# The edge stage of a graph network: straight-line code, two layers folded into one weight, and the gate moved to the raw attributes

## What was changed

All loops of the edge stage are written out, so that every index is a constant; the copies of indices into small buffers and the one-element multiplies ahead of the indirect DMAs are gone, and `places` holds the places of all edges. `ew2 @ lew` is computed once on the chip; `eb1`, `eb2 @ lew` and `leb` come in through two more rows of the transposed attributes, a one and the gate. The gate is multiplied into the raw attributes in the preparation. The embedding gains a second matmul of two rows for each column of edges, and the second layer and its eviction are gone. VectorE adds the embedding straight from PSUM, one step earlier than before.

```diff
 # load_and_prepare
-                pol = e["attr"][:, :].rearrange("p (c f) -> p c f", f=17)[:, :, 0]
-                dve.tensor_scalar(e["gate"][:, :], pol, 0.0, 1.0, ALU.max, ALU.min).then_inc(split, 1)
-                dve.wait_ge(split, 5 * len(names) + 1)
-                dve.tensor_scalar(e["gate"][:, :], e["gate"][:, :], 0.01, None, ALU.add)
+                fields = e["attr"][:, :].rearrange("p (c f) -> p c f", f=17)
+                dve.tensor_scalar(e["gate"][:, :], fields[:, :, 0], 0.0, 1.0, ALU.max, ALU.min).then_inc(gated, 1)
+                dve.wait_ge(gated, 1)
+                dve.tensor_scalar(fields[:, :, 0], e["gate"][:, :], 0.01, None, ALU.add).then_inc(gated, 1)
+                dve.wait_ge(gated, 2)
+                dve.tensor_tensor(fields[:, :, 1:17], fields[:, :, 1:17],
+                                  fields[:, :, 0:1].to_broadcast([P, EC, RAW]), ALU.mult)
 # messages, GpSimd
-                def copy_entries(i, c):
...
-                    anchor_on_pool(pool, tick, 1)
...
+                for b in xg:
+                    pool.memset(b[:, :, :], 0.0).then_inc(cleared, 1)
...
+                def gather(k):
+                    wait(pool, hs_ready, k - 5)
+                    for u in range(G):
+                        n = G * k + u
+                        pool.indirect_dma_start(
+                            out=xg[k % 6][:, u, :], out_offset=None, in_=x,
+                            in_offset=bass.IndirectOffsetOnAxis(ap=e["xrow"][:, n:n + 1], axis=0),
+                            bounds_check=N - 1, oob_is_err=False).then_inc(gathered[k % 6], 16)
+
+                def scatter(k):
                     pool.wait_ge(placed, k + 1)
...
-                run_steps(pool, K, U, [(2, copy_entries), (0, gather), (2, scatter)])
+                in_order(K, [(0, gather), (2, scatter)])
 # messages, TensorE
-                def second(i, c):
...
+                def embed(k):
                     pe.wait_ge(e1_ready, k + 1)
-                    pe.matmul(e2_ps[:, :], e["ew2"][:, :], e1_t[c % 2][:, :], start=True, stop=True).then_inc(e2_done, 1)
...
+                    pe.wait_ge(joined_ready, 2)
+                    wait(pe, summed, k - 1)
                     for u in range(G):
+                        to = emb_ps[k % 2][:, u // 2, u % 2 * D:(u % 2 + 1) * D]
+                        pe.matmul(to, e1_t[k % 3][:, u * P:(u + 1) * P], joined[:, :], start=True, stop=False)
+                        last = pe.matmul(to, raw_t[k % 4][0:2, u * P:(u + 1) * P], offsets[:, :], start=False, stop=True)
                     last.then_inc(emb_done, 1)
...
+                pe.matmul(e1_ps[:, 0:D], ew2_t[:, :], e["lew"][:, :], start=True, stop=True)
+                pe.matmul(psum[0:2, 2, 0:D], e["eb2"][:, :], e["lew"][:, :], start=True, stop=True).then_inc(joined_done, 1)
+                pe.wait_ge(joined_ready, 2)
+                in_order(K, [(1, turn), (1, count_earlier_lanes(0)), (1, count_the_rest(0)),
+                             (1, count_earlier_lanes(1)), (2, first), (1, count_the_rest(1)),
+                             (1, count_earlier_lanes(2)), (1, count_the_rest(2)),
+                             (1, count_earlier_lanes(3)), (4, embed), (1, count_the_rest(3))])
 # messages, VectorE
-                    wait(dve, scattered[c % 2], 16 * G * (3 * i + c // 2))
                     dve.wait_ge(ranked, G * (k + 1))
...
-                    dve.tensor_copy(anchor[:, :], eps[:, :])
...
+                    dve.tensor_tensor(emb[k % 3][:, :, :].rearrange("p g d -> p (g d)"),
+                                      emb_ps[k % 2].rearrange("p b n -> p (b n)"),
+                                      hs[k % 3][:, :, :].rearrange("p g d -> p (g d)"), ALU.add).then_inc(summed, 1)
...
-                def scale(i, c):
...
+                in_order(K, [(1, read_rank(0)), (5, add), (1, read_rank(1)), (1, read_rank(2)),
+                             (2, take_stats), (3, invert), (1, read_rank(3)), (0, one_hot), (3, factors),
+                             (2, aggregate), (1, place)])
```

More of the change, by code:

```diff
@@ L56, in run_steps, with in_order @@
     outside(range(first + rounds * unroll, max(lag + items for lag, _, items in stages)))
+def in_order(count, stages):
+    deepest = max(lag for lag, _ in stages)
+    for s in range(count + deepest):
+        for lag, body in stages:
+            if 0 <= s - lag < count:
+                body(s - lag)
 class Phase(ExitStack):
@@ L133, in program @@
         rest = keep("rest", [P, P], BF16)
-        banks = [whole.enter_context(nc.psum_tensor(f"bank{n}", [P, 512], F32)) for n in range(8)]
+        psum = whole.enter_context(nc.psum_tensor("psum", [P, 8, 512], F32))
+        banks = [psum[:, n, :] for n in range(8)]
         counted = banks[7]
@@ L158, in program @@
                 xrow=ek("xrow_of_src", [P, EC], I32),
-                ew1=ek("ew1_sb", [RAW, P], F32), ew2=ek("ew2_sb", [P, P], F32),
-                lew=ek("lew_sb", [P, D], F32), eb1=ek("eb1_sb", [P, 1], F32),
-                eb2=ek("eb2_sb", [P, 1], F32), leb=ek("leb_wide", [P, D], F32))
+                ew1=ek("ew1_sb", [RAW + 2, P], F32), ew2=ek("ew2_sb", [P, P], F32),
+                lew=ek("lew_sb", [P, D], F32),
+                eb2=ek("eb2_sb", [P, 2], F32), leb=ek("leb_sb", [2, D], F32))
             load_and_prepare(nc, setup, e, iota, ident, ones16, eps, w_sb, bias3, lng_sb, lnb_sb, wide,
@@ L216, in load_and_prepare @@
         numbered = sem("numbered")
+        gated = sem("gated")
         sets = [(w_sb[n][:, :, :], a[n].rearrange("(c p) n -> p c n", p=P)) for n in ("w1", "w2", "wt0", "wt1")]
-        sets += [(e["ew1"][:, :], a["ew1"]), (e["ew2"][:, :], a["ew2"]), (e["lew"][:, :], a["lew"]),
+        sets += [(e["ew1"][2:RAW + 2, :], a["ew1"]), (e["ew2"][:, :], a["ew2"]), (e["lew"][:, :], a["lew"]),
                  (lng_sb[:, :], a["ln_g"].rearrange("(c p) -> p c", p=P)),
                  (lnb_sb[:, :], a["ln_b"].rearrange("(c p) -> p c", p=P)),
-                 (e["eb1"][:, :], a["eb1"].rearrange("(p c) -> p c", c=1)),
-                 (e["eb2"][:, :], a["eb2"].rearrange("(p c) -> p c", c=1)),
-                 (e["leb"][:, :], a["leb"].partition_broadcast(P))]
+                 (e["ew1"][1:2, :], a["eb1"].partition_broadcast(1)),
+                 (e["eb2"][:, 1:2], a["eb2"].rearrange("(p c) -> p c", c=1)),
+                 (e["leb"][0:1, :], a["leb"].partition_broadcast(1))]
         sets += [(wide[n][:, j * D:(j + 1) * D], a[n].partition_broadcast(P))
@@ L262, in _ @@
             def _(act):
-                act.wait_ge(raw_cleared, len(names))
+                act.wait_ge(raw_cleared, len(names) + 3)
                 for n in names:
@@ L274, in _ @@
                     pool.memset(raw[n][:, :], 0.0).then_inc(raw_cleared, 1)
+                pool.memset(e["ew1"][0:2, :], 0.0).then_inc(raw_cleared, 1)
+                pool.memset(e["eb2"][:, 0:1], 0.0).then_inc(raw_cleared, 1)
+                pool.memset(e["leb"][:, :], 0.0).then_inc(raw_cleared, 1)
                 pool.memset(e["ends"]["dst"][:, :], NO_NODE).then_inc(padded, 1)
@@ L401, in _, with messages @@
                 dve.tensor_copy(row_of[:, :], both[:, :, 1])
-def messages(nc, dims, e, iota, ident, eps, slots, x, msg_rows, banks, counted):
+def messages(nc, dims, e, iota, ident, eps, slots, x, msg_rows, psum):
     N, EC, NT = dims["N"], dims["EC"], dims["NT"]
     G = 4
-    U = 6
     K = EC // G
+    W = 18
     own = Phase(nc)
@@ L420, in sem @@
             return own.sem(name)
-        PADDED = G * 17 + P
+        PADDED = (G - 1) * W + P
         hot = [[sb(f"hot_dst{n}_{u}", [P, NT], BF16) for u in range(G)] for n in range(2)]
@@ L424, in messages @@
         picked = [sb(f"picked_dst{n}", [P, NT], BF16) for n in range(2)]
-        place_now = [sb(f"place_now_dst{n}", [P, G], I32) for n in range(2)]
-        entry_now = [sb(f"entry_now_dst{n}", [P, G * 2], I32) for n in range(2)]
+        places = sb("places_dst", [P, EC], I32)
         attr_now = [sb(f"attr_now{n}", [P, PADDED], F32) for n in range(2)]
-        row_now = [sb(f"row_now{n}", [P, G], I32) for n in range(6)]
         xg = [sb(f"xg{n}", [P, G, D], F32) for n in range(6)]
[L430 to L435, removed]
+        raw_t = [sb(f"raw_t{n}", [W, G * P], F32) for n in range(4)]
+        e1_t = [sb(f"e1_t{n}", [P, G * P], F32) for n in range(3)]
         stats = [sb(f"e_stats{n}", [P, G, 6], F32) for n in range(2)]
@@ L443, in messages @@
         msg = [sb(f"msg{n}", [P, G, D], F32) for n in range(2)]
-        raw_ps, e1_ps, e2_ps = banks[0:3]
-        emb_ps = [banks[3:5], banks[5:7]]
+        ew2_t = sb("ew2_t", [P, P], F32)
+        joined = sb("ew2_lew", [P, D], F32)
+        offsets = sb("emb_offsets", [2, D], F32)
+        raw_ps, e1_ps = psum[:, 0, :], psum[:, 1, :]
+        emb_ps = [psum[:, 3:5, :], psum[:, 5:7, :]]
+        counted = psum[:, 7, :]
         zero = sb("zero_dst", [P, NT], BF16)
@@ L453, in messages @@
         placed = sem("placed_dst")
```

(166 more changed lines are left out.)

40 lines of the change are left out of this document (7 added, 33 removed).

## The computation

```python
h = relu(layernorm(x))
polarity = clip(edge_attr[:, 0:1], 0, 1)
raw      = edge_attr[:, 1:]                    # 16 fields
e        = relu(raw @ ew1 + eb1) @ ew2 + eb2   # 16 -> 128 -> 128
gated    = e * (polarity + 0.01)
edge_emb = gated @ lew + leb                   # 128 -> 256
msg      = relu(h[src] + edge_emb)
aggr     = segment_sum(msg, dst)
# then: dense layers with a layer norm, and two layers of neighbour means
```

## The kernel as it stood

| what | value |
|---|---|
| median of 3 runs | 3285.78 us (3284.54 to 3285.98) |
| span of the profiled execution | 3281.0 us |
| edge stage in it | about 40 to 603 us |
| in 60 to 300 us, of 240 us: GpSimd busy | 184.49 us |
| TensorE busy | 169.01 us |
| VectorE busy | 167.23 us |
| ScalarE busy | 102.58 us |
| granted TensorE clock there | 0.79 |
| granted clock over the whole span | 0.944 |

### Profiler output for the unedited kernel

How to read it: one execution, slowest core, us unless ns; L and a number is a source line. 1 busy time by engine, 2 the same in 40 slices (tenths; PEclk the granted TensorE clock), 3 DMA queues, 4 the chain that set the end, 5 groups by cost and what they waited for, 6 DMA issues and landing times. The chain is left out here.

```text
span 3281.0 us, 74224 instructions
## 1 busy us (share of the span) xinstructions
PE 2882.6 (88%) x15684; PEld 2288.5 (70%) x15684; DVE 2596.0 (79%) x9105; ACT 2379.8 (73%) x5401; POOL 2254.3 (69%) x3396
## 2 busy tenths in 40 slices
PE   3767666499999999999998699999996899999997
PEld 1333333288888888888887588888885777777775
DVE  4767777578888888888887488888886788889888
ACT  1434444378888888888888388888886677777777
POOL 4777777576666666666663577777774777777774
PEclk9777877699999999999999799999998999999999
DMA  3222222334444444454444366666664688888886
GB/s 89 78 84 95 92 90 90 111 118 159 158 159 162 160 158 158 158 163 160 157 157 137 117 191 193 192 192 191 192 191 134 207 251 250 250 249 255 252 247 203
DMA packets 315743, 545.49 MB, mean 166 GB/s; under 512 B 80575, under 2 KB 83560, under 8 KB 315523
## 3 DMA queue, kind: packets, MB, share of 16 engines
q1 hardware_dynamic: 233696, 438.90, 40.9%
q0 software_dynamic: 78400, 103.22, 11.7%
q10 hardware_dynamic: 3554, 2.45, 0.3%
HBM read 389.78 MB, written 231.70 MB: 189 GB/s over the span
## 5 line engine op out<-in xcount | busy, mean ns | idle before, releaser
L1397 POOL DMA_INDIRECT C_nb<-rows,C_rows_now x392 | 429.1, 1095 | 145.9 <-issue 138.6
L1037 POOL DMA_INDIRECT mb<-rows,rows_now x392 | 407.5, 1040 | 175.9 <-issue 175.0
L1397 POOL DMA_INDIRECT B_nb<-rows,B_rows_now x392 | 401.8, 1025 | 157.7 <-issue 157.4
L1441 PE MATMUL bank<-wt_sb,C_ht 128*128 128x256 f32 x1568 | 395.6, 382 | 0.0
L1078 PE MATMUL bank<-w_sb,ht 128*128 128x256 f32 x1568 | 394.6, 381 | 0.0
L1441 PE MATMUL bank<-wt_sb,B_ht 128*128 128x256 f32 x1568 | 392.8, 380 | 0.0
L1098 PE MATMUL bank<-w_sb,r 128*128 128x256 f32 x1568 | 371.1, 380 | 3.0 <-ACT r L1159 3.0
L1098 PEld LDWEIGHTS bank<-w_sb,r 128*128 128x128 f32 x1568 | 283.0, 190 | 33.9 <-ACT r L1159 3.5
L1441 PEld LDWEIGHTS bank<-wt_sb,C_ht 128*128 128x128 f32 x1568 | 269.3, 192 | 46.3 <-issue 0.6
L1078 PEld LDWEIGHTS bank<-w_sb,ht 128*128 128x128 f32 x1568 | 268.4, 191 | 45.9 <-issue 0.3
L1441 PEld LDWEIGHTS bank<-wt_sb,B_ht 128*128 128x128 f32 x1568 | 267.3, 190 | 45.5
(11 more groups left out here) (211 smaller groups left out, 8260.0 us busy)
## 6 DMA issues: line engine op xcount, KB each, us to landing
xb<-in_x_dram SPq DMA_DIRECT2D x195, 256.0 KB
x_rows<-x1b SPq DMA_DIRECT2D x195, 256.0 KB
rows<-h2b SPq DMA_DIRECT2D x195, 256.0 KB
B_hb<-rows SPq DMA_DIRECT2D x195, 256.0 KB
rows<-B_y SPq DMA_DIRECT2D x195, 256.0 KB
C_hb<-rows SPq DMA_DIRECT2D x195, 256.0 KB
C_xb<-x_rows SPq DMA_DIRECT2D x195, 256.0 KB, 3.6
out_dram<-C_res SPq DMA_DIRECT2D x195, 256.0 KB
```

The source lines that it names most:

```text
L1037: pool.indirect_dma_start(out=mb[c % 8][:, j, :], out_offset=None, in_=msg_rows, in_offset=bass.IndirectOffsetOnAxis(ap=rows_now[c % 8][:, ...
L1397: pool.indirect_dma_start(out=nb[c % 6][:, j, :], out_offset=None, in_=table, in_offset=bass.IndirectOffsetOnAxis(ap=rows_now[c % 6][:, j: ...
L1441: last = pe.matmul(part, ht[c % 2][:, f, j, :], w[:, f, :], start=False, stop=(f == 1))
```

## Expected

GpSimd's eight indirect DMAs were taken to bound each edge step: 49 steps from 11.5 to 10.5 us, 3.5 given back, floor 3242 us. Allowing for the ring, steps of 10.5 to 11.0 save 24 to 47: 3257 us, 3240 to 3293.

## Measured

Slower: a run takes 7.1% more time than it did.

The changed kernel took 3517.61 us (median of 4, 3516.16 to 3518.41) against 3285.88 us before: 7% slower, ratio 1.0705 with a 95% interval of 1.069 to 1.072. The span of the profiled execution is 3514.4 us.

The account below looks back on a forecast made before the run.

Parts of the forecast that it names:

- the price of the offset matmuls: Edge stage, TensorE: eight two-row matmuls, with as many columns as the embedding, were given its 2.5 us per step.
- the ring between TensorE and VectorE: Edge stage: rank, count, next rank; 10.1 us in the step before, forecast about 11.7 at mixed clock, 10 to 10.5 at full.
- 0.7 us saved by the second layer: Edge stage: removing this 1.92 us ahead of a count saves perhaps 0.7, as most of it hid behind VectorE.
- a clock nearer full: Edge stage: TensorE pauses less without long place waits, so its clock rises from 0.79 and a step takes 10.5 to 11.0 us.
- the floor of a step: Edge stage, GpSimd: eight indirect DMAs at 1.31 us each (1.00 busy, 0.31 idle) need 10.5 us.
- the rest of its 11.5 us: Edge stage, GpSimd: the other microsecond of a step goes to index copies, one-element multiplies and loop bookkeeping.
- VectorE's waits for the scatters: Edge stage: VectorE stood 90.9 us in 34 waits for the place buffer; the change removes them.
- The multiply in the preparation: Preparation, VectorE: one added multiply over 3,136 columns of the attributes costs about 3.5 us.
- My way to the other side: Edge stage: clock stays 0.79, the ring at 11.7 us limits, time near 3300 us; slower by over 0.2% given 0.14.

## Afterwards

### Why the prediction was wrong

**The main cause.** The change puts a two-row matmul behind each 128-row matmul of the embedding. In the embedding TensorE then changes its row extent (the number of rows over which a matmul sums) eight times in a step, each weight load behind a change starts only after an idle 0.65 us, and the whole stage of edges stays at the 1.2 GHz level. A step went from 11.5 to 16.4 us; 49 x 4.9 us is 240 us, and the stage is 231 us longer, the kernel 232. Shown by one edit: with the same offset matmuls over 128 rows, 126 of them zeros, the kernel took 3237.9 us where the change takes 3517.6. With 64 rows it took 3503.3 us, with 96 rows 3234.9 (one run each).

**The step that failed: the price of the offset matmuls.** I gave them the embedding's 2.5 us, because they have as many columns, and so 5 us to the whole block. It took 9.4 us. This block stands in the ring between TensorE and VectorE (count, rank, next count), which I had put at 10.1 us before, with 0.7 us saved by the second layer. With 9.4 us in place of the embedding's 2.5 the same sum gives 10.1 - 0.7 - 2.5 + 9.4 = 16.3 us, and 16.4 were measured. The price by columns held for matmuls of one row extent in a run: the same 16 instructions over 128 rows took 3.5 us at the full clock, and eight two-row ones grouped behind the 128-row ones took 1.9 us. What I left out is the change of extent. At the lower clock a pair of instructions takes 1.15 us with it and 0.85 us without, so eight changes cost 2.4 us of a step, 118 us in all. Of the 9.4 us, then, some 3.5 are the work at the full clock, 2.4 the changes, and the other 3.5 about what the lower clock adds.

The trace before had the sign, and I read past it. This is its timeline of TensorE's weight loads, in the very step that I had priced:

```profile
313.62 0.50 PEld L540 LDWEIGHTS bank<-raw_t,ew_sb 16*128 16x128 f32 x2 [0.64 <-issue]
...
315.93 0.66 PEld L546 LDWEIGHTS bank<-e_t,ew_sb 128*128 128x128 f32 x2 [0.18 <-issue]
```

Both loads stand behind a 128-row count. That of the 16-row first layer waits 0.64 us for nothing visible, that of the 128-row second layer 0.18 us. The Trainium skill, TensorEngine Tiling (Array Packing), section Key Properties, names such a cost: "Changing tiling mode (not just tile) drains the TensorE"; the same page lists modes of 32, 64 and 128 rows under Available Configurations. The runs agree with that as far as they go: two or 64 rows among 128-row matmuls have the gap, 96 rows don't. That the gap is this drain, no run shows.

**The second failed step: a clock nearer full.** I argued that TensorE would pause less and so be granted more. In the changed kernel it was busy 716 of 789 us and stayed at the lower level; with 64-row offsets the record says 0.54 while TensorE is busy 227 of 250 us. With the offsets over 128 or 96 rows it was granted 0.82 to 0.87 at some 200 busy us of 240 to 250, and without the offset matmuls 0.71 to 0.77 at some 176. Busy time by the profile therefore doesn't foretell the clock. Nor did the gain need a clock nearer full: without the offset matmuls, at 0.71 to 0.77, below the 0.79 of before, the kernel still took 3235.9 us. That the low clock comes with the eight changes is shown; by what way, and how the chip decides, is not. The two also add to each other: a gap is 0.33 us at the full clock and 0.65 at the lower one.

**What held.** GpSimd's eight DMAs of 1.31 us were the floor of a step, and I put the rest of its 11.5 us down to the index copies, the one-element multiplies and the loop's bookkeeping. With those gone and the offsets over 128 rows the step read is 10.5 us and the kernel takes 3238 us, where I had put the floor at 3242; how the microsecond is shared among the three was not measured. VectorE's waits for the scatters, also gone, were no part of it: before, GpSimd stood idle ahead of its DMAs for its own issue alone (73.4 and 53.2 us). The multiply in the preparation took 3.43 us, forecast 3.5. My way to the other side, the ring as the limit at an unchanged clock and 3300 us, had the right limit, but it was sized by the same wrong price, and the clock fell. The 10.1 us that I called a step at a mixed clock were mostly at the lower level already (0.53 granted from 312 to 320.8 us). Two of my sums are slightly off: 49 steps of 11.5 less 49 of 10.5 us is 49 us and not 47, and 10.1 - 0.7 + 2.5 is a ring of 11.9 us and not 11.7. Neither bears on the outcome.

**The rivals that fell.** Without the offset matmuls, all else of the change in place, the kernel took 3235.9 us: straight-line code, the single PSUM tensor and the addition from PSUM cost nothing that can be seen. The added columns as the cause fell with the offsets over 128 rows, which have the same columns (3237.9 us), and few rows as such with those over 64 rows, which cost what two do (3503.3 us).

### What to carry to other kernels

Before pricing a small matmul by its columns, look at the rows of its neighbours: if they differ in extent, look up in the trace what the weight load behind such a change waits, and count the changes, not the matmuls. Padding the rows with zeros up to the neighbours' extent cost next to nothing here (3237.9 us, against 3235.9 without the offset matmuls) and brought back 280 us; grouping those of one extent brought back 215 in one run, in an order that leaves part of the result out. And where a ring between two other engines runs just behind the pace-setter, add it up with the new work in it, at both clocks, before counting what the pace-setter gains.

### What was not expected of the hardware

- A weight load behind a change of row extent (from 128 to 2, 16, 18 or 64 rows, and from 2 or 64 back) came after an idle 0.64 to 0.65 us at the lower clock and, where one was seen there, 0.32 to 0.33 us at the full one; between 128 and 96 rows it did not. The changed kernel paid 0.30 us for each.
- TensorE stayed at 1.2 GHz for a whole stage of 800 us in which the profile has it busy 91% of the time. The granted clock of that stretch reads 1.00; the duration of a known instruction, 0.53 us instead of 0.33, is the safer witness.
